# Deformable-convolution sampling weights computed per 512 tokens instead of per 128-token tile

### What is the reference?

```python
x1 = _gelu(layer_norm(depthwise_conv(inputs)))           # per token, 256 channels
offset = (x1 @ w_off + b_off).reshape(B, H, W, G, K2, 2)  # G = 8 groups, K2 = 9 points
mask = softmax((x1 @ w_mask + b_mask).reshape(B, H, W, G, K2), axis=-1)
px = (PAD + arange(W)) + (kx + offset[..., 0])            # py alike
samp = bilinear_gather(pad(inputs @ w_in + b_in), px, py) # 72 points of a token
out = sum(samp * mask[..., None], axis=4) @ w_out + b_out
```

### What does the change do?

Indices and weights are computed once per 512 tokens, at the place where offsets were copied out of PSUM (ln_e). VectorE reads the projection from PSUM itself, works on four tiles an instruction in scratch space that the convolution and the table also use, and SyncE stores 360 numbers a token. Per tile, SyncE loads them into one of two buffers, which holds the indices for GpSimd and the weights for VectorE. This load is issued after the second product of the tile two before (it waits for c_own), where the load of offsets used to be issued at the start of that tile. GpSimd waits for this load instead of for VectorE's indices. The function weights is gone from VectorE and ScalarE.

```diff
-        offs_d = nc.dram_tensor("offsets", (B * TILES, P, NPROJ), F32, kind="Internal").ap()
+        samp_d = nc.dram_tensor("sampling", (B * TILES, P, NW), F32, kind="Internal").ap()
...
-        osb = R2[:, 1, 0:QT * NPROJ]
+        R2f = R2[:, :, :].rearrange("p s n -> p (s n)")
+        hat = R2f[:, 0:2 * QT * NOFF].rearrange("p (a m) -> p a m", a=2)
+        lb = R2f[:, 2 * QT * NOFF:2 * QT * NOFF + QT * GK]
+        wy = R2f[:, 2 * QT * NOFF + QT * GK:2 * QT * NOFF + 3 * QT * GK].rearrange("p (a m) -> p a m", a=2)
+        lg = wy.rearrange("p a m -> p (a m)")[:, 0:2 * QT * G].rearrange("p (i g) -> p i g", i=2)
+        wout = sb("wout", [P, QT, NW])
...
-                                do("sum_a", n, par, part, first // 2 - SPLIT * part + i)
+                                do("sum_a", n, par, half, part, first // 2 - SPLIT * part + i)
...
                                 if not (final and image_end and last):
-                                    do("weights", n + 2, par, half + 1, *where)
+                                    do("offsets_in", n + 2, par, half + 1)
...
                             do("tile_loads", n, b, first + s)
-                            if not (final and image_end and last):
-                                do("offsets_in", n + 2, par, half + 1)
...
             def ln_e(fi, s, first=False):
                 c = fi * CHUNKS + s
-                sp.wait_ge(S["osb"], c + 1)
-                sp.dma_start(offs_d[at(c * QT, QT), :, :].rearrange("q p n -> p q n"),
-                             osb.rearrange("p (q n) -> p q n", q=QT)).then_inc(S["offst"], 16)
+                sp.wait_ge(S["w_done"], c + 1)
+                sp.dma_start(samp_d[at(c * QT, QT), :, :].rearrange("q p n -> p q n"), wout[:, :, :])\
+                    .then_inc(S["offst"], 16)
                 sp.wait_ge(S["offst"], (c + 1) * 16)
                 sp.sem_inc(S["off_stored"], 1)
 
             def offsets_in(n, slot, half):
-                sp.wait_ge(S["of_used"], n + 1)
+                sp.wait_ge(S["c_own"], n * 2 + 2)
                 hold(sp)
-                sp.dma_start(of[:, slot, :], offs_d[at(n, 1), :, :].rearrange("o p n -> p (o n)"))\
+                sp.dma_start(win[:, slot, :], samp_d[at(n, 1), :, :].rearrange("o p n -> p (o n)"))\
                     .then_inc(S[f"of{slot}"], 16)
...
                     n = b * TILES + (SPLIT * part + i) * 2 + slot
-                    pool.wait_ge(S["idx_ready"], n + 1)
+                    pool.wait_ge(S[f"of{slot}"], (b * (TILES // 2) + SPLIT * part + i + 1) * 16)
...
                 act.wait_ge(S["ln_scale"], c + 1)
-                act.wait_ge(S["off_stored"], c + 1)
...
             def ln_e(fi, s, first=False):
                 c = fi * CHUNKS + s
-                act.wait_ge(S["proj"], c + 2)
-                act.activation(osb.rearrange("p (a n) -> p a n", a=2), psO[:, :, 0:2 * NPROJ], ACT.Copy)\
-                    .then_inc(S["osb"], 1)
-
-            def weights(n, slot, half, b, tile):
-                act.wait_ge(S["lm"], n + 1)
-                act.activation(lb[:, 1, :], lb[:, 0, :], ACT.Exp).then_inc(S["mexp"], 1)
+                act.wait_ge(S["lm"], c + 1)
+                act.activation(lb, lb, ACT.Exp).then_inc(S["mexp"], 1)
...
+            def ln_e(fi, s, first=False):
+                c = fi * CHUNKS + s
+                w, own = Steps(c, W_STEPS), S["w_own"]
+                proj = psO[:, :, 0:2 * NPROJ].rearrange("p a (b n) -> p a b n", b=2)
+                def every(x):
+                    return x.unsqueeze(1).unsqueeze(1).broadcast_to([P, 2, 2, x.shape[-1]])
+                def two(x):
+                    return x.rearrange("p (a b n) -> p a b n", a=2, b=2)
                 def points(x):
+                    return x.rearrange("p (g k) -> p g k", k=K2)
                 def each(x):
+                    return x.unsqueeze(2).broadcast_to([P, QT * G, K2])
+                def tiles(x):
+                    return x.rearrange("p (q k) -> p q k", q=QT)
+                dve.wait_ge(S["proj"], c + 2)
+                dve.wait_ge(S["off_stored"], c + 1)
+                hold(dve)
+                dve.tensor_tensor(two(lb), proj[:, :, :, NOFF:NPROJ], every(om_bc[:, NOFF:NPROJ]), ALU.add).then_inc(own, 1)
+                dve.wait_ge(own, w.next())
+                dve.tensor_reduce(lg[:, 0, :], points(lb), AX.X, ALU.max).then_inc(own, 1)
+                dve.wait_ge(own, w.next())
+                dve.tensor_tensor(points(lb), points(lb), each(lg[:, 0, :]), ALU.subtract).then_inc(S["lm"], 1)
+                pos, rnd = hat[:, 0, :], hat[:, 1, :]
+                def axis(x, a):
+                    return x.rearrange("p (k a) -> p k a", a=2)[:, :, a]
+                dve.tensor_tensor(two(pos), proj[:, :, :, 0:NOFF], every(om_bc[:, 0:NOFF]), ALU.add).then_inc(own, 1)
+                dve.wait_ge(own, w.next())
+                dve.tensor_tensor(tiles(axis(pos, 1)), tiles(axis(pos, 1)),
+                                  const("trow")[:, at(s * QT, QT)].unsqueeze(2).broadcast_to([P, QT, GK]), ALU.add)\
                     .then_inc(own, 1)
                 dve.wait_ge(own, w.next())
+                dve.tensor_scalar(pos, pos, -1.0, W + 2.0, ALU.max, ALU.min).then_inc(own, 1)
+                dve.wait_ge(own, w.next())
+                dve.tensor_scalar(rnd, pos, -0.5, MAGIC, ALU.add, ALU.add).then_inc(own, 1)
+                dve.wait_ge(own, w.next())
+                dve.tensor_scalar(rnd, rnd, -MAGIC, 0.0, ALU.add, ALU.max).then_inc(own, 1)
+                dve.wait_ge(own, w.next())
+                dve.tensor_scalar(rnd, rnd, float(H), None, ALU.min).then_inc(own, 1)
+                dve.wait_ge(own, w.next())
+                ib = wout[:, :, GK:2 * GK]
+                dve.scalar_tensor_tensor(ib, tiles(axis(rnd, 1)), float(PITCH), tiles(axis(rnd, 0)), ALU.mult, ALU.add)\
                     .then_inc(own, 1)
                 dve.wait_ge(own, w.next())
+                dve.scalar_tensor_tensor(wout[:, :, 0:GK].bitcast(I32), ib, float(G),
+                                         const("gidx").unsqueeze(1).broadcast_to([P, QT, GK]), ALU.mult, ALU.add)\
+                    .then_inc(own, 1)
+                w.next()
+                dve.tensor_tensor(pos, pos, rnd, ALU.subtract).then_inc(own, 1)
+                dve.wait_ge(own, w.next())
+                dve.tensor_scalar(rnd, pos, -1.0, None, ALU.add).then_inc(own, 1)
+                dve.wait_ge(own, w.next())
+                hatf = hat.rearrange("p a m -> p (a m)")
                 dve.scalar_tensor_tensor(hatf, hatf, -1.0, hatf, ALU.mult, ALU.min).then_inc(own, 1)
                 dve.wait_ge(own, w.next())
                 dve.tensor_scalar(hatf, hatf, 1.0, 0.0, ALU.add, ALU.max).then_inc(own, 1)
                 w.next()
+                dve.wait_ge(S["mexp"], c + 1)
+                dve.tensor_reduce(lg[:, 0, :], points(lb), AX.X, ALU.add).then_inc(own, 1)
+                dve.wait_ge(own, w.next())
+                dve.reciprocal(lg[:, 1, :], lg[:, 0, :]).then_inc(own, 1)
+                dve.wait_ge(own, w.next())
+                dve.tensor_tensor(points(lb), points(lb), each(lg[:, 1, :]), ALU.mult).then_inc(own, 1)
+                dve.wait_ge(own, w.next())
+                w.end()
+                hats = hat.rearrange("p a (k x) -> p a k x", x=2)
+                dve.tensor_tensor(wy, hats[:, :, :, 1], lb.unsqueeze(1).broadcast_to([P, 2, QT * GK]), ALU.mult)\
+                    .then_inc(S["w_y"], 1)
+                dve.wait_ge(S["w_y"], c + 1)
                 for a in range(2):
+                    out_a = wout[:, :, GK:NW].rearrange("p q (k a) -> p q k a", a=4)[:, :, :, 2 * a:2 * a + 2]
+                    ins = dve.tensor_tensor(
+                        out_a, tiles(wy[:, a, :]).unsqueeze(3).broadcast_to([P, QT, GK, 2]),
+                        hats[:, :, :, 0].rearrange("p b (q k) -> p q k b", q=QT), ALU.mult)
+                ins.then_inc(S["w_done"], 1)
...
-                dve.wait_ge(S["c_own"], n * 2 + j + 1)
+                dve.wait_ge(S["c_own"], n * 2 + j + 5)
...
-            def sum_a(n, slot, part, half):
-                dve.wait_ge(S["w_own"], (n + 1) * W_STEPS)
-                dve.wait_ge(S[f"gath{part}{slot}"], (half + 1) * (GK * 16))
+            def sum_a(n, slot, half, part, turn):
+                dve.wait_ge(S[f"of{slot}"], (half + 1) * 16)
+                dve.wait_ge(S[f"gath{part}{slot}"], (turn + 1) * (GK * 16))
```

More of the change, by code:

```diff
@@ L36 @@
 NPROJ = NOFF + GK
+NW = GK + 4 * GK
 TILES = N // P
@@ L98, in end @@
         assert self.n == self.per, (self.n, self.per)
-W_STEPS, CONV_STEPS, LN_STEPS, NORM_STEPS, VQ_STEPS, Q_STEPS, A_STEPS, X_STEPS = 18, 2 * K2, 9, 8, 3, 3, 4, 6
+W_STEPS, CONV_STEPS, LN_STEPS, NORM_STEPS, VQ_STEPS, Q_STEPS, A_STEPS, X_STEPS = 17, 2 * K2, 9, 8, 3, 3, 4, 6
 HK = GK // 2
@@ L172, in build @@
         img0 = gath[:, :, :, :].rearrange("p s k q -> p (s k q)")[:, 0:CH * N].rearrange("p (h n) -> p h n", h=CH)
```

(72 more changed lines are left out.)

### Where does the old version spend its time?

One profiled execution on the slowest core, in us unless ns is written; L12 is line 12 of the kernel. 1 busy time (PEld: TensorE's weight loads), 2 busy tenths in 40 slices (PEclk: granted clock), 3 DMA queues, 4 the chain that ended last, 5 costly groups with the idle time before them and its releaser, 6 DMA issues.

```text
span 34082.8 us, 144403 instructions
## 1 busy us (share of the span) xinstructions
PE 8767.5 (26%) x30664; PEld 6047.8 (18%) x30664; DVE 13727.5 (40%) x18638; ACT 3824.8 (11%) x7806; POOL 18741.4 (55%) x18436
## 2 busy tenths in 40 slices
PE   2011222312222222231222312223122221222225
PEld 1011111211112111121111211112111211111113
DVE  3324333354423544235432354323543335442454
ACT  1000000021000210002100021000210002100123
POOL 5756645555455554556555565455555556555650
PEclk6555565655656556565555655556555565565566
DMA  2211111211112111121111211112111121111211
GB/s 71 61 55 57 53 48 55 63 55 56 48 56 63 56 54 48 56 61 57 53 52 54 62 56 53 52 54 63 56 53 55 50 64 57 50 48 46 61 52 37
DMA packets 1065007, 1875.06 MB, mean 55 GB/s; under 512 B 328689, under 2 KB 567537, under 8 KB 1064562
## 3 DMA queue, kind: packets, MB, share of 16 engines
q0 software_dynamic: 589824, 1209.14, 12.8%
q1 hardware_dynamic: 474738, 661.42, 5.9%
HBM read 1564.11 MB, written 305.14 MB: 55 GB/s over the span
## 4 chain that ended last, share of the span: by engine, by line
issue 40%; another core or an unknown queue 27%; DVE 15%; PE 6%; POOL 5%; ACT 3%; SPq 2%; DVEq 1%; DMA 0%; ACTq 0%; POOLq 0%
POOL gath L657 5%; DVE samp L1450 4%; DVE gath L1443 3%; PE psF L885 3%; PE psP L885 2%; DVE R L1335 2%; PE psM L885 1%; ACT R L700 1%; DVE wx L1265 1%; ACT wx L805 1%; SPq L274 1%; DVEq L1335 0%; DVEq L1334 0%; DVE R L1315 0%
## 5 line engine op out<-in xcount | busy, mean ns | idle before, releaser
L657 POOL DMA_INDIRECT gath<-table,idx x18432 | 18741.2, 1017 | 14203.0 <-DVE idx L1407 8397.2
L1450 DVE TENSOR_REDUCE samp<-gath 128x128 f32<-128x4608 f32 x512 | 4066.7, 7943 | 3.2
L1443 DVE TENSOR_TENSOR gath<-gath,wts 128x4608 f32<-128x4608 f32 x512 | 2534.3, 4950 | 1560.6 <-DMA gath<-table,idx 1495.6
L1472 DVE SCALAR_TENSOR_TENSOR x1t<-psS,cols,xr 128x128 f32<-128x128 f32 x512 | 155.8, 346 | 5647.1 <-remote 4478.1
L885 PE MATMUL psF<-w_in,stg 128*128 128x256 f32 x4352 | 1343.6, 477 | 1599.5 <-issue 832.5
L885 PE MATMUL psP<-wx,R 128*128 128x256 f32 x3072 | 1259.1, 569 | 1235.1 <-issue 892.0
L805 ACT ACTIVATE wx<-big,nb,x1c 128x1024 f32<-128x1024 f32 x1024 | 1260.1, 1232 | 2535.8 <-DVE dn L1265 1837.1
L1265 DVE CUSTOM_DVE_ANT_0 wx<-wx,big 128x1024 f32<-128x1024 f32 x1024 | 1241.8, 1224 | 549.3 <-issue 277.4
L885 PEld LDWEIGHTS psF<-w_in,stg 128*128 128x128 f32 x4352 | 1045.8, 246 | 1881.0 <-issue 1307.0
L1194 DVE TENSOR_REDUCE qmx<-psP 128x8 f32<-128x256 f32 x256 | 108.7, 425 | 3097.6 <-remote 2218.6
L885 PE MATMUL psM<-big 128*128 128x128 f32 x8192 | 1219.5, 320 | 438.1 <-DVE big L1157 394.6
(11 more groups left out here) (173 smaller groups left out, 14128.8 us busy)
## 6 DMA issues: line engine op xcount, KB each, us to landing
gath<-table,idx POOLq DMA_INDIRECT x18432
xp<-x SPq DMA_DIRECT2D x384, 512.0 KB
table<-R SPq DMA_DIRECT2D x238, 512.0 KB
x<-xp SPq DMA_DIRECT2D x128, 512.0 KB
R<-in_xT SPq DMA_DIRECT2D x112, 512.0 KB
xr<-in_xT SPq DMA_DIRECT2D x256, 128.0 KB
x<-x1t SPq DMA_DIRECT2D x256, 128.0 KB
out<-R SPq DMA_DIRECT2D x256, 128.0 KB
```

The source lines that it names most:

```text
L657: pool.indirect_dma_start(gath[:, slot, k, :], None, table[:, :], bass.IndirectOffsetOnAxis(ap=idx[:, slot, k:k + 1].bitcast(U32), axis=0))\
L1443: dve.tensor_tensor(quads, quads, wts[:, slot, k, :].rearrange("p k a -> p (k a)").unsqueeze(2) .broadcast_to([P, HK * 4, GC]), ALU.mult). ...
L1450: return dve.tensor_reduce(samp[:, j * P:(j + 1) * P].rearrange("p (g c) -> p g c", g=G // 2), gath[:, slot, j * HK:(j + 1) * HK, :].rearr ...
L1472: ins = dve.scalar_tensor_tensor(x1t[:, h, :], psS[:, 1, h, :], cols[:, 3, h:h + 1], xr[:, h, :], ALU.add, ALU.add)
```

### What were the times without the change?

| what | value |
|---|---|
| time, median of 3 runs (range) | 26643.33 us (26637.62 to 26647.94) |
| span of the profiled execution | 34082.8 us |
| busy: GpSimd (POOL) | 18741.4 us, 55% |
| busy: VectorE (DVE) | 13727.5 us, 40% |
| busy: TensorE (PE), weight loads (PEld), ScalarE (ACT) | 8767.5, 6047.8 and 3824.8 us |
| software (gather) and hardware DMA queues | 12.8% and 5.9% of 16 engines |
| a stretch of 1007 us in the code lookup | DVE 359.77, POOL 476.18 us busy |
| a stretch of 250 us in the gated attention | DVE 148.51, POOL 179.41 us busy |

### What was expected?

The prediction took the start of the gather, after VectorE's indices, to set the pace outside the gated attention. Some 600 us saved there, less about 300 us lost beside the attention, gave 26,330 us, range 25,850 to 26,850 us.

### Did it help?

The kernel needs nearly the same time, 0.24% more.

The changed kernel takes 26700.9 us (median of 11 runs, 26683.65 to 26731.34), and the kernel before 26643.36 us beside it: a ratio of 1.0024, with a 95% interval of 1.0015 to 1.0032. It is 57 us slower, where 313 us less had been forecast.

A forecast was written before the change was run, and what follows sets the result against it.

The forecast's parts named there:

- The start of the gathers: In the 192 tiles outside the gated attention, gathers wait for indices; starting when the sums end saves 3.1 us each, some 600 us.
- The 8397.2 us of GpSimd waiting for indices: GpSimd's longest idle time, taken from the profile as ended by the indices VectorE has just made: 8397.2 us in all.
- The cost of the work per chunk: On VectorE, some 21 instructions on four tiles at once cost about 14 us instead of 4 x 6.0 us.
- 300 us of loss: Beside the gated attention, 64 steps each get 14 us more work and 6 us less: 510 us at most, about 300 counted.
- The rival named in the prediction: VectorE's 21 gaps of 0.8 us in 64 chunks add 1,080 us, giving about 27,600 us; slower by over 0.2%: chance 0.25.

### Why was the prediction wrong?

**The start of the gathers did not set the pace.** The prediction held that in the 192 tiles outside the gated attention a gather starts when its indices are ready, so that 3.1 us a tile, 600 us in all, would be saved. This step failed. GpSimd issues gathers back to back, 0.305 us apart, from the first to the last of all 18432, before the change and after it. A new profile of the unchanged kernel, with a span of 26661.1 us, shows every tile's indices ready at least 47 us ahead of their first gather, and GpSimd without a wait for them. With the index computation made three times as long, 990 us more work on VectorE, the unchanged kernel stayed at a ratio of 0.9999 (0.9989 to 1.0008). What the change took away had been hidden before.

**Where the reading went wrong.** The 8397.2 us of GpSimd waiting for indices came from a profile whose execution spanned 34082.8 us, 28% over the timed 26643 us. The text ahead of the prediction warned that the idle time of this execution was not to be taken over, and the prediction took it over. A sum from the same page would have shown it: gathers 18741.2 us, 18432 gaps of 0.30 us that the timeline shows between them, 5530 us, the 215 us ahead of the first gather and the 1138 us after the last make 25,624 us, 96% of the timed 26643 us. No room is left for 8397 us of waiting. In that execution VectorE itself was behind. The same row of its products, in the first profile and in the new one, shows it hardly waiting for gathers in the first:

```profile
L1443 DVE TENSOR_TENSOR gath<-gath,wts 128x4608 f32<-128x4608 f32 x512 | 2534.3, 4950 | 1560.6 <-DMA gath<-table,idx 1495.6 <-issue 64.2 <-DVE R L1335 0.7
...
L1443 DVE TENSOR_TENSOR gath<-gath,wts 128x4608 f32<-128x4608 f32 x512 | 2538.0, 4957 | 8907.6 <-DMA gath<-table,idx 8907.6
```

Its first product of a tile came 106 us (median) after the tile's last gather had ended on GpSimd, against 1.6 us in the new profile. Indices were made after such sums, so gathers waited for VectorE as a whole, and not for the 3.1 us of the indices. What held VectorE up in that execution is not known.

**The cost of the work per chunk was sized well, and did not matter as priced.** The forecast was 14 us of VectorE for each chunk of 512 tokens instead of 24 us; the new instructions add up to 12.6 us. VectorE's busy time fell by 13703.8 - 13116.9 = 587 us. But VectorE waits 8840 us for gathers, and the gated-attention steps, beside which the chunks are made, were not paced by it: 300 us of loss there were forecast from VectorE's own time, and none shows, since the gaps between gathers stayed at 0.305 us.

**The rival named in the prediction was not it either.** It gave VectorE 21 gaps of 0.8 us in each chunk, beside a running gather, and 27,600 us. The new instructions run with almost no gap (2.2 us of idle time for most of the groups, in all 64 chunks together); only the first of a chunk waits for TensorE, 168.1 us in all or 2.6 us a chunk.

**What made it 57 us slower: gathers got longer.** Between a profile of each kernel the gathers grew from 19683.6 to 19744.0 us, 60.4 of the 68.4 us between the spans; 1.6 us lie ahead of the first gather and 6.4 us behind the last. The 60.4 us are a difference of two terms. Gathers that were held up (over 0.964 us; what they took beyond 0.944 us, summed) rose from 2268 to 2351 us, 83 us more. Those that nothing held took 944.9 ns in the profile before and 943.6 ns after, 23 us less in all. That is not the change: the first profile of the kernel before shows 943.6 ns too, and one chip showed 944.9 to 945.0 ns in three profiles, of both kernels, where another showed 943.6 ns in two. By place, the gathers of the last 8 tiles of images 1 to 6, beside the gated attention, were held 539 us before and 621 us after; those of the first image, where chunks are made too, 258 and 280 us; those of the other tiles of images 1 to 6, now free of weights, 1190 and 1168 us; those of the last image 281 and 283 us.

By the instruction that held them, 29 of the 83 us are the index and weight work itself (50 us before, 79 us after, and 74 us where only the products of the sums were changed). The largest part, 37 us, is the gated attention's product with its sum, whose code did not change (135 and 172 us); it stood at 168 us or more in all four profiles of the kernel with work per chunk and at 131 and 135 us in the two with work per tile. The last 17 us are the convolution's steps (63 and 80 us); they did not come again in the three other profiles with work per chunk (62 to 65 us), and the profiled run of the changed kernel was 30 us slower than its median. The two parts that repeat add up to 66 us here, about the loss of 57 us. So the work lengthens gathers more in its new form and place than in the old, and more than half of these 66 us fall under an instruction that the change did not touch.

**The mechanism** is that some VectorE instructions hold up a gather that starts while they run: it ends 0.82 us after the instruction, instead of 0.944 us after its own start. These are mostly instructions with two tensor sources in SBUF (the products, the convolution's steps, the attention's product with its sum). The sums, of 7.94 us and with one source, leave gathers at 0.94 us. Two groups of equal length show what the sources do:

```profile
L1254 DVE CUSTOM_DVE_ANT_0 wx<-wx,big 128x1024 f32<-128x1024 f32 x1024 | 1244.8, 1224 | 428.6 <-ACT wx L800 380.2
...
L1146 DVE TENSOR_TENSOR big<-psO,cst 128x1024 f32<-128x1024 f32 x256 | 313.6, 1225 | 135.7 <-PE psO L874 135.1 <-issue 0.6
```

The first, the attention's product, has both sources in SBUF, and all 393 gathers that started under it, 0.3 us or more ahead of its end, were held. The second has one of its two in PSUM, and of 200 such gathers none was. Doing the two last products of each chunk four more times lengthened the gathers by 122 us and the time by 128 to 149 us. The Trainium skill (SBUF — State Buffer, section "SBUF: two separate sides") says that VectorE and GpSimd share one pair of SBUF ports by an exclusive lock, held for a whole instruction, and that a VectorE instruction with two SBUF inputs takes it only against a GpSimd instruction that reads SBUF.
A long instruction is met by a gather more often and holds it longer, so that four tiles in one instruction can cost more than four instructions: the 512 products of 0.34 us that fill the weights held gathers for 13 us before, and the 128 of 0.90 us that replace them 32 us after. The largest case shows it by experiment: the 512 products of the sums, 4.95 us each, lengthen gathers by 2015 us, 3.9 us each; cut in twelve pieces of 0.55 us they left the time at 25351.06 us, 1350 us less. For the chunk itself this is not shown: with its last two products cut into eight of 0.34 us, the time was 26742.91 us, not less than 26700.9 us.

**What stays open.** Why the attention's product holds gathers for longer was not tested; it follows the chunk's work in the same step, so its place against the gathers may have shifted. In the 79 us of the weights, 65 gathers (17 us) are counted whose ends fit no VectorE end; 63 of them lie under the chunk's work. Why eight short products in a row hold a gather as one instruction would is open too.

### What carries over to other kernels?

Before a wait in a profile is priced, compare the span of that execution with the timed one, and add up the busy time and the fixed gaps of the busiest queue: if they fill the timed execution, no wait of that engine is there to be gained. When GpSimd issues indirect gathers without a pause, work on the other engines is worth only what it does to the gathers. Look there for VectorE instructions with two sources in SBUF, the long ones first; here cutting the longest into pieces of about half a microsecond gained 5%, where taking 587 us of work off VectorE lost 0.2%.

### What did the runs show of the hardware?

A gather of 128 rows of 512 bytes takes GpSimd 0.944 us and 0.305 us to the next one, whichever tile it belongs to. A product of 4.95 us on VectorE makes one gather 3.9 us longer, in 510 of 512 cases; of the 2821 gathers in the changed kernel's profile that lie wholly under a sum of 7.94 us none took over 0.961 us. The order of the starts decides: in the same profile 405 gathers that had started 2 to 932 ns ahead of such a product took 0.957 us at most, and the products took 4.95 us beside them too and began without waiting for their end. The Trainium skill (SBUF — State Buffer, section "A bandwidth-pool intuition that's wrong (but worth ruling out)") measured a transfer issued by GpSimd beside a VectorE copy as blocked until about 115 ns after VectorE's end. Here the gather's instruction ends 0.82 us after it, 0.12 us sooner than an undisturbed gather takes from its start; where the 0.12 us go is open. That a row of eight products of 0.34 us holds a gather to the end of the last one, and pieces of 0.55 us do not, is not what a lock for one instruction at a time would give; nor is a product that begins while a gather runs what a lock held by the gather to its end would give.
